# Masked attention over a graph: the values of a chunk in every second slot, and another order on VectorE

### What does this kernel compute?

```python
h = jnp.maximum(_layernorm(x, axis=-1), 0.0)
qkv = (h @ w_qkv).reshape(b, n, 3, H, hd).transpose(2, 0, 3, 1, 4)
q, k, v = (qkv[0], qkv[1], qkv[2])
attn = jnp.einsum('bhnd,bhmd->bhnm', q, k) * scale
attn = jnp.where(adj[None, None] == 0, -jnp.inf, attn)
attn = jax.nn.softmax(attn, axis=-1)
o = jnp.einsum('bhnm,bhmd->bhnd', attn, v).transpose(0, 2, 1, 3).reshape(b, n, d)
o = o @ w_proj + b_proj
ln = (o - mu) * jax.lax.rsqrt(var + LN_EPS) * ln_gamma + ln_beta
out = x + o + ln
```

### What does the change do?

TensorE does both parts of a chunk's values in even slots and none in odd slots. VectorE takes both maxima of an odd slot before the first low parts; `standardise` comes ahead of the maxima; the statistics of the next batch's tiles are taken two at a time in even slots 12, 14, 16 and 18, at the end of VectorE's slot. ScalarE and GpSimd follow with two tiles at a time; the rest of their order is as it was.

```diff
-STATS_AT = {12 + t: t for t in range(TILES)}
+STATS_AT = {12 + 2 * i: (2 * i, 2 * i + 1) for i in range(TILES // 2)}
...
-            def values_of(b, s, first):
-
-                part = (s + 1) % 2
-                n = s // 2 - 2 if part else (s - 3) // 2
-                if n >= 0:
-                    values(b, n // CHUNKS, n % CHUNKS, part)
-                elif not first:
-                    values(b - 1, PAIRS - 1, CHUNKS + n, part)
+            def values_of(g):
+
+                n = g // 2 - 2
+                if g % 2 == 0 and n >= 0:
+                    for part in range(2):
+                        values(n // (PAIRS * CHUNKS), n // CHUNKS % PAIRS, n % CHUNKS, part)
...
                     if s % 2 and g >= 5:
                         scale_heads((g - 5) // 2)
+                    if prior and prior[0][0] == "proj":
+                        standardise(b + prior[1], prior[0][1])
                     mask_and_max(g, 0, s % TILES, first and s < TILES)
+                    if s % 2:
+                        mask_and_max(g, 1, s % TILES, first and s < TILES)
                     if behind:
                         low_transposed(g - 1, 0, j, chunk)
-                    mask_and_max(g, 1, s % TILES, first and s < TILES)
+                    if s % 2 == 0:
+                        mask_and_max(g, 1, s % TILES, first and s < TILES)
...
-                    if prior and prior[0][0] == "proj":
-                        standardise(b + prior[1], prior[0][1])
-                    if s in STATS_AT and not last:
-                        x_statistics(b + 1, STATS_AT[s])
...
+                    if s in STATS_AT and not last:
+                        for t in STATS_AT[s]:
+                            x_statistics(b + 1, t)
...
                     if s - 1 in STATS_AT and not last:
-                        relu_norm(b + 1, STATS_AT[s - 1])
+                        for t in STATS_AT[s - 1]:
+                            relu_norm(b + 1, t)
```

More of the change, by code:

```diff
@@ L492, in batch @@
                         transposes(g - 1, 1)
-                    values_of(b, s, first)
+                    values_of(g)
                     if here:
@@ L515, in _ @@
                 transposes(B * SLOTS - 1, h)
-            values(B - 1, PAIRS - 1, CHUNKS - 2, 1)
-            for part in range(2):
-                values(B - 1, PAIRS - 1, CHUNKS - 1, part)
+            for c in (CHUNKS - 2, CHUNKS - 1):
+                for part in range(2):
+                    values(B - 1, PAIRS - 1, c, part)
             for t in range(TILES):
@@ L923, in batch @@
                     if s in STATS_AT and not last:
-                        x_scale_and_shift(b + 1, STATS_AT[s])
+                        for t in STATS_AT[s]:
+                            x_scale_and_shift(b + 1, t)
                 if last:
```

### What does the profiler show before the change?

How to read it: one execution, slowest core, us unless ns; L and a number is a source line. 1 busy time by engine, 2 the same in 40 slices (tenths; PEclk the granted TensorE clock), 3 DMA queues, 4 the chain that set the end, 5 groups by cost and what they waited for, 6 DMA issues and landing times.

```text
span 3926.6 us, 90986 instructions
## 1 busy us (share of the span) xinstructions
PE 3840.9 (98%) x34816; PEld 2594.8 (66%) x34816; DVE 3415.5 (87%) x6174; ACT 2695.8 (69%) x5002; POOL 1050.5 (27%) x1542
## 2 busy tenths in 40 slices
PE   5999999999999999999999999999999999999996
PEld 3676666667666676666766666666666766667664
DVE  5889889898988989888898888988989888888987
ACT  4776767767676676766767677676766767667664
POOL 4104133141321404223041230413314132230413
PEclk9999999999999999999999999999999999999999
DMA  3001010010100101011010100101002010110100
GB/s 138 10 21 62 21 54 23 22 63 22 55 19 24 60 22 55 22 49 33 21 59 24 47 30 20 62 25 50 24 20 64 21 56 22 33 50 21 59 16 29
DMA packets 105934, 149.80 MB, mean 38 GB/s; under 512 B 21152, under 2 KB 53920, under 8 KB 105504
## 3 DMA queue, kind: packets, MB, share of 16 engines
q1 hardware_dynamic: 105504, 143.99, 11.4%
HBM read 109.84 MB, written 34.08 MB: 37 GB/s over the span
## 4 chain that ended last, share of the span: by engine, by line
PE 95%; DVE 2%; ACT 1%; issue 1%; DMA 0%; POOL 0%; SPq 0%; DVEq 0%; POOLq 0%
PE ps_f L435 33%; PE ps_t L403 24%; PE ps_o L417 18%; PE ps_s L391 18%; PE ps_f L475 2%; DVE ps_s L553 1%; DVE pt L544 1%; ACT probs_even L796 0%; ACT w_stage L796 0%; PE ps_s L435 0%; ACT pt L783 0%; DMA w_stage<-in_L_gnn_w_qkv 0%; DVE w_stage L743 0%; DVE o_t L578 0%; DVE w_part L703 0%
## 5 line engine op out<-in xcount | busy, mean ns | idle before, releaser
L544 DVE SCALAR_TENSOR_TENSOR pt<-ps_t,pt 128x512 f16<-128x512 f32 x2048 | 1312.8, 682 | 182.7 <-ACT pt L783 179.3
L553 DVE CUSTOM_DVE_ANT_0 ps_s<-ps_s,mask,score_scale 128x1024 f32<-128x1024 f32 x1024 | 1317.0, 1286 | 86.6 <-PE ps_s L391 74.3
L783 ACT ACTIVATE pt<-ps_t 128x512 f16<-128x512 f32 x2048 | 1108.2, 596 | 377.4 <-PE ps_t L403 365.1
L417 PE MATMUL ps_o<-pt,v 128*64 128x256 f16 x12288 | 769.6, 275 | 0.6 <-DVE o_f L560 0.6
L894 POOL TENSOR_TENSOR ot_lo<-o_f,ot_hi 128x256 f16<-128x256 f32 x256 | 171.2, 669 | 2075.7 <-ACT ot_hi L789 2075.7
L417 PEld LDWEIGHTS ps_o<-pt,v 128*64 128x64 f16 x12288 | 631.9, 110 | 87.0 <-issue 85.8
L796 ACT ACTIVATE probs_even<-ps_s,neg_max 128x1024 f32<-128x1024 f32 x512 | 570.3, 1114 | 140.4 <-DVE neg_max L553 140.4
L796 ACT ACTIVATE w_stage<-ps_s,neg_max 128x1024 f32<-128x1024 f32 x512 | 570.0, 1113 | 24.3 <-DVE neg_max L553 23.7
L403 PEld LDWEIGHTS ps_t<-ident,w_stage 128*128 128x128 f32 x4096 | 456.6, 141 | 165.6 <-issue 125.1
L403 PE MATMUL ps_t<-ident,w_stage 128*128 128x128 f32 x4096 | 546.4, 276 | 14.9 <-DVE pt L544 14.9
L403 PEld LDWEIGHTS ps_t<-ident,probs_even 128*128 128x128 f32 x4096 | 456.3, 141 | 153.9 <-issue 119.2
(11 more groups left out here) (114 smaller groups left out, 4457.4 us busy)
## 6 DMA issues: line engine op xcount, KB each, us to landing
xt<-in_x SPq DMA_DIRECT2D x128, 256.0 KB, 2.9
w_stage<-in_x SPq DMA_DIRECT2D x32, 1024.0 KB, 7.1
inv_b<-inv_rows SPq DMA_DIRECT2D x512, 64.0 KB, 2.6
out<-xt SPq DMA_DIRECT2D x120, 256.0 KB, 2.1
inv_rows<-inv_turned SPq DMA_DIRECT2D x1024, 0.5 KB
pt<-in_adj SPq DMA_DIRECT2D x2, 2048.0 KB, 10.4
w_stage<-in_L_gnn_w_qkv SPq DMA_DIRECT2D x4, 768.0 KB, 8.4
out<-w_stage SPq DMA_DIRECT2D x8, 256.0 KB, 2.0
```

The costliest lines, as they stand in the source:

```text
L417: last = nc.tensor.matmul(ps_o[h * HD:(h + 1) * HD, :], v[:, w // 2, ve, t, col:col + HD], pt[:, c % 2, pe_, h, t, :], start=(t == 0 and v ...
L544: nc.vector.scalar_tensor_tensor(out=pt[:, c, 1, h, tiles, col:col + P], in0=ps_t[:, half, :, :], scalar=P_SCALE, in1=pt[:, c, 0, h, tiles ...
L553: nc.vector.tensor_tensor_reduce(ps_s[:, h, :], ps_s[:, h, :], mask[:, j, :], score_scale[:], HUGE, ALU.add, ALU.min, neg_max[:, h:h + 1]) ...
L783: nc.scalar.activation(pt[:, c, 0, h, half * 4:half * 4 + 4, col:col + P], ps_t[:, half, :, :], ACT.Copy, scale=P_SCALE).then_inc(pt_high, 1)
```

### What were the times without the change?

| what | value |
|---|---|
| time, median of 3 | 3928.94 us (3928.22 to 3930.01) |
| profiled execution: time, span | 3928.47 us, 3926.6 us |
| busy: TensorE, VectorE, ScalarE, GpSimd | 3840.9, 3415.5, 2695.8, 1050.5 us |
| share of the span | 98%, 87%, 69%, 27% |
| chain that ended last, share of TensorE | 95% |
| granted clock of TensorE | 0.998 |

### Did it help?

Run time went up by 15.3%.

The changed kernel takes 4528.09 us (4525.81 to 4533.28) against 3928.95 us: the ratio is 1.1527, interval 1.1507 to 1.1547, or 599 us slower. The forecast was slower, 4115 us; the loss is about three times what it priced.

A forecast was written before the change was run, and what follows sets the result against it. TensorE, busy 98% of the span, was taken as the bound; 11 x 0.83 + 4 x 0.63 - 0.15 = 11.5 us lost a batch, 184 us in 16 batches, gave about 4115 us, range 4065 to 4165.

The forecast's parts named there:

- The step that failed: Odd slots: VectorE taking both maxima first doesn't help, because the exponential waits on ScalarE behind the block's copy; no separate size.
- The chain it priced: Odd slots without values: TensorE's next scores wait about 0.9 us for the second exponential behind ScalarE's copy; 0.83 us lost a pair.
- The four pairs that also transpose the next input: Four odd slots a batch: transposes of the normalised input fill part of the wait, so about 0.63 us lost each.
- the 5.7 us that TensorE waited before: Kernel before: TensorE's total wait for the exponentials, read as showing that its scores after odd slots hardly ever wait.
- the step that rests on it: Kernel before: the scores after the odd slot shown have 0.51 us to spare, so TensorE hardly ever waits there.
- The pair around the end of a batch: Last slot of a batch: it has a projection and no copy, and gains about 0.15 us.
- eleven pairs: Pairs whose odd slot has a copy and no input transposes: 0.83 us lost each, 11 a batch.
- The way to the other side: Second exponential ends earlier, TensorE doesn't wait; each pair saves a values switch, some 40 us in all, 3888 us; faster 0.05.

### Why was the prediction right in its direction and wrong in its size?

**The main cause was left out.** Of the 599 us that the change costs (3929 to 4528 us), 381 come from one call: VectorE's standardising of the projected rows, moved from the middle of the slot to its head, ahead of both maxima. With that call alone put back, the changed kernel took 4146.8 us. It needs the reciprocal deviation from GpSimd, and GpSimd makes it behind the heads' low parts and the addition of beta. VectorE stood 3.24 us before it in a slot of 9.56 us, 340 us in 105 waits in all; both maxima, the exponentials and the low parts stood behind VectorE, and TensorE stood 3.32 us for those. Once it ran, the call itself took 1.48 us instead of 0.54, beside an addition of GpSimd. By the starts of the scores over the whole run, about 306 of the 381 us lie in the odd slots after projections, and about 75 in the even slots next to them; one of these took 10.15 us instead of 8.62, with a mean granted clock of TensorE of 0.84. Two runs frame it. The kernel before with only this call moved took 4441.3 us, 513 us more than without, and waited 339 us there; so the costs of the two moves don't simply add up, and 381 us is what this call costs on top of the moved values. The changed kernel with GpSimd's deviation put first took 4134.1 us, and the call ran in 0.54 us within the time of the scores.

**The step that failed** is the sentence that VectorE's new order doesn't help because the exponential waits on ScalarE behind the copy of the block. It weighed only the order of the two maxima. That part was right: with the values alone moved and VectorE's order as before, the kernel took 4152.3 us, not to be told from 4146.8. But the call for the standardised rows was moved too, and the prediction gave it no term. The trace of before held the answer, in the odd slot whose scores start at 2016.37: VectorE's first maximum, GpSimd's deviation, and the standardising in its old place.

```profile
2018.03 1.29 DVE L553 CUSTOM_DVE_ANT_0 ps_s<-ps_s,mask,score_scale 128x1024 f32<-128x1024 f32 x1
...
2020.58 0.55 POOL L883 TENSOR_TENSOR o_aff<-o_aff,minus_half 128x1 f32<-128x1 f32 x1
...
2022.80 0.54 DVE L608 TENSOR_SCALAR norm_t<-o_t,o_mv,o_aff 128x512 f32<-128x512 f32 x1
```

The deviation is out at 2021.13, so with GpSimd's order as it is, whatever stands ahead of that maximum and needs the deviation holds it up by some 3 us (an estimate from these rows).

**The chain it priced was found, a little dearer.** The prediction said that without values an odd slot ends in a wait for the second exponential, behind the copy, and that a pair of slots loses 0.83 us. With the standardising call put back, the scores after one odd slot start at 2212.42, behind an exponential that is out at 2212.27, and a pair takes 15.50 to 15.59 us instead of 14.64, about 0.9 lost. With the exponential moved ahead of the copy as well, where no input is transposed, odd slots fell to 6.00 us in the shortest cases and the time from 4146.8 to 4096.1 us; then VectorE's low parts held the even slots. The four pairs that also transpose the next input were priced at 0.63 us and lost 0.56. One reading of the prediction named the wrong row: the 5.7 us that TensorE waited before belong to the exponentials of even slots, and those of odd slots had 3.1 us in 6 waits. Both are small, so the step that rests on it stands.

**Smaller misses** make up the step from the 184 us forecast to the 219 us that are left once the call is put back. The pair around the end of a batch was said to gain 0.15 us; it takes 15.59 us instead of 14.64. Its odd slot has no copy and did shrink to 6.00 us, but the even slot then took 9.59, as its first transposes waited 0.82 us for VectorE's low parts. That is 1.1 us a batch, 18 us. One more even slot takes 9.10 instead of 8.63 us, 8 us in all, and the 0.07 us by which each of eleven pairs was priced too low makes 12; the four pairs priced too high take 4 back.

**The way to the other side**, a gain of a switch into and out of the values in each pair, wasn't seen. Where an odd slot without values waited for nothing it took 6.00 us, and an even slot with both parts took 8.63 us when nothing held it up: 14.63 us together (an estimate, as no pair had both) against 14.64 before.

### What carries over to other kernels?

Before a call is moved up on one engine, look in the trace at when its latest input is made, and what stands ahead of that input on the engine that makes it. A consumer that waited for nothing in its old place may have been covered there, and whatever is queued behind it pays for the uncovered wait. And when an engine seems full of work, check what that work hides: the values here covered the copy and the exponential, so taking them from every second slot cost about 0.9 us a pair even though the work was the same.

### What did the runs show of the hardware?

**VectorE's standardising beside GpSimd.** It takes 0.52 to 0.55 us in the slots where GpSimd does nothing large beside it, and 1.48 us in one slot after the change, where it starts at 2318.37 just after GpSimd's 1.26 us addition at 2318.30. The groups of instructions after the change have it at 1458 ns in the mean, with 340.1 us of idle time before:

```profile
L606 DVE TENSOR_SCALAR norm_t<-o_t,o_mv,o_aff 128x512 f32<-128x512 f32 x120 | 175.0, 1458 | 340.1 <-POOL o_aff L886 340.1
```

and those of the changed kernel with GpSimd's deviation put first at 637 ns, with no idle time:

```profile
L606 DVE TENSOR_SCALAR norm_t<-o_t,o_mv,o_aff 128x512 f32<-128x512 f32 x120 | 76.4, 637 | 0.0
```

The Trainium skill, SBUF — State Buffer, section Who interferes with whom, says that VectorE and GpSimd share a pair of ports, and that a tensor_scalar in a two-port mode is blocked until a GpSimd operation that began first has ended. The trace agrees in the main: the operation ends at 2319.85, 0.29 us after GpSimd's addition. In all seven kernels, each of the 330 of these operations that began beside such an addition ended 0.28 to 0.32 us after it, whether the addition had 0.23 us left or 1.2. The 0.28 us are less than the 0.54 us of the operation alone, and that it runs in a two-port mode is not shown by itself. The move of the call made this collision regular, since the same GpSimd step that releases the call is followed at once by the addition.

**TensorE's clock.** Its mean granted clock was 0.998 before, 0.971 after, and 0.997 with the standardising call put back. Three stretches of the kernel after follow: an even slot at full clock, and the scores and the whole of another even slot. A row gives the length, the busy times of TensorE, its weight loads, VectorE, ScalarE and GpSimd, then the granted clock and the share and rate of DMA.

```profile
2305.97:2314.59 8.62, 8.62 (x89) 5.96 (x88) 7.99 (x15) 5.16 (x10) 0.00 (x0) 1.00 0.00 0
...
2324.15:2326.82 2.67, 2.67 (x13) 0.72 (x12) 1.29 (x2) 0.75 (x2) 0.00 (x0) 0.50 0.00 0
...
2324.15:2334.30 10.15, 10.15 (x89) 6.46 (x88) 8.10 (x15) 5.12 (x10) 0.00 (x0) 0.84 0.00 0
```

The second slot's scores ran at 0.50 of the clock, so at 1.2 instead of 2.4 GHz, and took 2.67 us instead of the 1.39 of the first (2305.97 to 2307.36); the whole slot took 10.15 instead of 8.62. TensorE had stood 3.32 us without a matmul shortly before. It had also stood 3.33 us before the first slot, which ran at full clock; so a wait of this length was followed by the lower clock in one case and not in the other. In the slots shown, the lower clock goes with 1.5 us more, and with the standardising call put back, where these waits are gone, the mean clock is back at 0.997.
